# The third adjacency product in its own PSUM bank, directly behind the first

## The diff under test

A table `AGG_BANK` gives the third adjacency product bank 6 in place of bank 7, where the third product with W is written later. Its call in `step` moves from behind `experts(g, 3, 0)` to directly behind `aggregate(0, one)`, ahead of `bias(g)`. The waits are changed with the banks: the second product waits for the split of the first, the third for `finish` of the graph before, and the third product with W for the readout of the third adjacency product. The order of the other engines stays.

```diff
+AGG_BANK = (7, 7, 6)
...
             def hi_agg(l, g, keep=True):
                 act.wait_ge(sem(f"agg{l}_done"), g.n + 1)
                 wait_from(act, sem(f"sup{l}_done"), g.n)
-                high = nc.scalar.copy(aT_hi[l][:, :], bank[7][:, 0:D])
+                high = nc.scalar.copy(aT_hi[l][:, :], bank[AGG_BANK[l]][:, 0:D])
                 if not keep:
                     high.then_inc(sem("aT0_hi"), 1)
                 else:
                     wait_from(act, sem(f"aT{l}_split"), g.n)
-                    nc.scalar.copy(aT[l][:, :], bank[7][:, 0:D]).then_inc(sem(f"aT{l}_kept"), 1)
+                    nc.scalar.copy(aT[l][:, :], bank[AGG_BANK[l]][:, 0:D]).then_inc(sem(f"aT{l}_kept"), 1)
...
                 elif l == 1:
                     pe.wait_ge(sem("hid0_ready"), g.n + 1)
-                    wait_from(pe, sem("aT2_kept"), g.n)
+                    pe.wait_ge(sem("aT0_split"), g.n + 1)
                 else:
                     pe.wait_ge(sem("hid1_ready"), g.n + 1)
-                    nxt = g.n + 2
-                    pe.wait_ge(sem("aT0_split"), min(nxt, B) if isinstance(nxt, int) else nxt)
+                    wait_from(pe, sem("x3_ready"), g.n)
                 src = xn[1] if l == 0 else hid[l - 1]
                 for c in range(KD):
-                    last = nc.tensor.matmul(bank[7][:, c * P:(c + 1) * P], src[:, c * P:(c + 1) * P],
+                    last = nc.tensor.matmul(bank[AGG_BANK[l]][:, c * P:(c + 1) * P], src[:, c * P:(c + 1) * P],
                                             adjTs[g.par][:, :], start=True, stop=True)
...
                 else:
-                    wait_from(pe, sem("x3_ready"), g.n)
+                    pe.wait_ge(sem("aT2_kept"), g.n + 1)
                 to = bank[SUPPORT_BANK[l]][:, 0:D]
...
                 if b1:
                     aggregate(0, one)
+                if b2:
+                    aggregate(2, two)
                 bias(g)
                 experts(g, 2, 1)
                 experts(g, 3, 0)
-                if b2:
-                    aggregate(2, two)
                 if nxt:
                     gate(new)
```

## What the kernel has to compute

```python
x = x + L0_gnn(layernorm(x), adj, nodemask, Wqk, Wv)        # attention over the nodes of a graph
x = x + L0_ffn(layernorm(x), W_gate, b_gate, ..., W_exp)    # 8 dense experts, weighted by a gate
x = x + L1_gnn(layernorm(x), adj, W1, b1, W2, b2, W3, b3)   # below
x = x + L1_ffn(layernorm(x), expert_weights, expert_indices, w1, w2)   # routed experts, top 2 of 8

def gcn_layer(x, adj, W, b):
    return adj @ (x @ W) + b
def L1_gnn(x, adj, W1, b1, W2, b2, W3, b3):
    x = relu(gcn_layer(x, adj, W1, b1))
    x = relu(gcn_layer(x, adj, W2, b2))
    return gcn_layer(x, adj, W3, b3)
```

## Where the time went without the edit

| | |
|---|---|
| median of 3 runs | 1185.19 us (1184.21 to 1188.05) |
| the profiled execution, its own time | 1186.65 us |
| its span in the profile | 1184.5 us |
| TensorE matmul busy | 1119.9 us (95%) |
| TensorE weight load busy (overlaps matmul) | 983.4 us (83%) |
| VectorE busy | 899.8 us (76%) |
| ScalarE busy | 574.4 us (48%) |
| GpSimd busy | 634.9 us (54%) |

### Its profile

How to read it: one execution, slowest core, us unless ns; L and a number is a source line. 1 busy time by engine, 2 the same in 40 slices (tenths; PEclk the granted TensorE clock), 3 DMA queues, 4 the chain that set the end, 5 groups by cost and what they waited for, 6 DMA issues and landing times.

```text
span 1184.5 us, 28326 instructions
## 1 busy us (share of the span) xinstructions
PE 1119.9 (95%) x7123; PEld 983.4 (83%) x7123; DVE 899.8 (76%) x2584; ACT 574.4 (48%) x1571; POOL 634.9 (54%) x960
## 2 busy tenths in 40 slices
PE   3889995999999979999999999999999999999996
PEld 2666674788888879999999998888888888888885
DVE  6687774888888875777777765888888888888882
ACT  2566663334334456767677673433343333433332
POOL 3353331366666555777767662455555555555432
PEclk8999997999999999999999999999999999999996
DMA  6556654122222216666666652122221222212100
GB/s 168 173 192 216 218 171 162 30 74 73 69 73 73 90 49 203 198 217 218 218 217 198 220 172 77 43 69 69 73 69 62 69 69 73 69 62 69 51 21 20
DMA packets 129952, 137.83 MB, mean 116 GB/s; under 512 B 15773, under 2 KB 121721, under 8 KB 129913
## 3 DMA queue, kind: packets, MB, share of 16 engines
q1 hardware_dynamic: 126840, 128.99, 34.7%
q0 software_dynamic: 3072, 8.39, 2.0%
HBM read 98.02 MB, written 39.32 MB: 116 GB/s over the span
## 4 chain that ended last, share of the span: by engine, by line
PE 74%; DVE 10%; issue 8%; POOL 3%; ACT 2%; DMA 1%; DVEq 1%; SPq 0%; POOLq 0%; ACTq 0%
PE bank L88 20%; PE bank L89 19%; PE bank L90 19%; PE bank L1489 6%; PE bank L1404 2%; DVE msplit L1297 2%; PE bank L1506 2%; DVE msplit L1290 1%; PE bank L1390 1%; PE bank L1471 1%; PE bank L1444 1%; DVE xn L342 1%; DVE even L1192 1%; POOL rstd L335 1%; PE bank L1433 1%
## 5 line engine op out<-in xcount | busy, mean ns | idle before, releaser
L88 PE MATMUL bank<-wsplit,xT_lo 128*128 128x512 f32 x512 | 209.2, 409 | 1.4 <-ACT my L908 1.4
L599 POOL TENSOR_TENSOR aT_lo<-aT,aT_hi 128x256 fp32r<-128x256 f32 x128 | 96.1, 751 | 210.7 <-ACT aT L829 210.7
L89 PE MATMUL bank<-wsplit,xT_hi 128*128 128x512 f32 x512 | 203.2, 397 | 0.0
L90 PE MATMUL bank<-wsplit,xT_hi 128*128 128x512 f32 x512 | 202.2, 395 | 0.0
L824 ACT CAST aT_hi<-bank 128x256 fp32r<-128x256 f32 x192 | 71.5, 373 | 227.6 <-PE bank L1489 226.9
L680 POOL TENSOR_TENSOR h_lo<-hf,h_hi 128x512 fp32r<-128x512 f32 x92 | 159.4, 1759 | 34.6 <-ACT hf L903 34.2
L1192 DVE SCALAR_TENSOR_TENSOR even<-bank,gw,even 128x256 f32<-128x256 f32 x320 | 153.7, 480 | 9.0 <-PE bank L90 2.7
L90 PEld LDWEIGHTS bank<-wsplit,xT_hi 128*128 128x128 f32 x512 | 96.4, 188 | 23.8
L88 PE MATMUL bank<-mT_hi,msplit 128*128 128x256 f32 x368 | 106.5, 289 | 6.5 <-issue 4.6
L88 PE MATMUL bank<-gnn_hi,aT_lo 128*128 128x256 f32 x384 | 110.5, 288 | 1.6 <-POOL aT_lo L599 1.5
L90 PE MATMUL bank<-gnn_hi,aT_hi 128*128 128x256 f32 x384 | 109.3, 285 | 0.0
(11 more groups left out here) (193 smaller groups left out, 3221.0 us busy)
## 6 DMA issues: line engine op xcount, KB each, us to landing
wraw<-in_L_ffn_w_dram SPq DMA_DIRECT2D x46, 1024.0 KB, 5.4
kept<-st SPq DMA_DIRECT2D x64, 192.0 KB, 1.9
xa<-in_x_dram SPq DMA_DIRECT2D x64, 128.0 KB, 2.1
vin<-kept SPq DMA_DIRECT2D x64, 128.0 KB, 2.1
xin<-in_x_dram SPq DMA_DIRECT2D x64, 128.0 KB, 2.2
out_dram<-xo SPq DMA_DIRECT2D x64, 128.0 KB
routed_x<-zeros SPq DMA_DIRECT2D x23, 256.0 KB, 2.2
mx<-routed_x SPq DMA_DIRECT2D x23, 256.0 KB, 2.7
```

Source lines behind the costliest of these rows:

```text
L88: pe.matmul(out, lhs_lo, rhs_hi, start=first, stop=False)
L89: pe.matmul(out, lhs_hi, rhs_lo, start=False, stop=False)
L90: return pe.matmul(out, lhs_hi, rhs_hi, start=False, stop=last)
L599: nc.gpsimd.tensor_tensor(aT_lo[l][:, :], aT[l][:, :], aT_hi[l][:, :].bitcast(F32), ALU.subtract).then_inc(sem(f"aT{l}_split"), 1)
```

## Timing with the edit

The kernel now needs 0.98% less time.

With the change the kernel takes 1173.76 us (median of 6 runs, 1173.57 to 1176.32) against 1185.38 us before (6 runs, 1184.21 to 1188.05): ratio 0.9902, 95% interval 0.9892 to 0.9912. That is 11.6 us less, four times the forecast gain and outside the range. The profiled execution took 1174.55 us.

A forecast was written before the change was run, and what follows sets the result against it. TensorE was taken to bound the kernel in the graph loops, running its fixed order nearly without gaps. About -2.0 us in the loop and -0.8 us at the end gave 1185.2 - 2.8 = 1182.4 us, range 1179.0 to 1186.3 us.

The forecast's parts named there:

- the forecast gain: Whole kernel: 2.8 us less, from 1185.2 to 1182.4 us; chance of faster by over 0.3% was 0.28.
- The step that failed: Graph loop: the bias product's 2.4 us of waits for the turned gate weights should vanish, about -2.0 us.
- The slack of VectorE: Graph loop: expert product behind the bias and its vector work come about 0.39 us later; vector engine's slack absorbs this.
- No new wait at the third product: Graph loop: bank 6 and the second hidden layer are ready 0.65 us or more before the moved product starts.
- The tail: Kernel's end: the third product's own 0.85 us hides in the 1.01 us wait for the first's split, -0.8 us.

## Afterwards

### Why the prediction was wrong: the wait was sized from the wrong count

**The main cause of the measured 11.6 us** is one wait in the loop. The bias product stood directly behind the first adjacency product and waited there for VectorE to split the turned gate weights. The moved product now fills that time. In the profiles the loop steps (1 to 20 and 22 to 62) lose 2.24 + 4.60 = 6.8 us of the 12.1 us between the spans. In the second half of the loop every other step is a long one, behind a step in which VectorE also sums the routed rows. Two runs show it from both sides. With the bias product alone moved one expert product later, in the kernel before, the time fell by 6.3 us, the same loop steps by 6.5 us in the profile, and the long steps from 10.94 to 10.66 us. With the third product back at its old place but in its new bank, the long steps were back at 10.94 us, and steps 22 to 62 at 436.38 us against 436.33 us before and 431.73 us after.

**The step that failed** is the size of this term. The prediction named the wait and said that it should vanish, and that held. It took 2.4 us (13 instances) for it from the matmul's line in the list of waits of TensorE, and rounded down to 2.0 us. That line counts from the modelled end of the matmul in front, which here lies 0.3 us behind the moment when the next could start, and the weight load of the same product has a line of its own, with another 7.3 us in 23 instances. The view of the bias product's own line gave the sum, 9.7 us in 36 instances, before the change and 0.4 us in 2 after. The starts give about the same: where nothing holds it, the bias product starts 0.36 us behind the adjacency product, and in the long steps it started 0.86 us behind it. The prediction rests on one step of the first half, where it was 0.39 us; the long steps of the second half don't enter it. Of the 9.7 us, about 3.3 us came back as a longer wait of the first adjacency product (4.7 us against 1.4 us), so that the loop gained 6.8 us and not 9 or more.

**The slack of VectorE**, which the prediction expected to take up the later start of the expert product behind the bias, did so in the common steps (10.20 us) and not in the long steps. One step earlier, VectorE's work on the third expert product came later, since that product now ends later. Its lines in that step before, and then after:

```profile
821.93 0.48 DVE L1192 SCALAR_TENSOR_TENSOR even<-bank,gw,even 128x256 f32<-128x256 f32 x1
...
823.33 0.17 DVE L1145 SCALAR_TENSOR_TENSOR gpart<-bank,gate_bias 128x9 f32<-128x9 f32 x1 [0.19 <-PE bank L1447]
```
```profile
818.68 0.48 DVE L1193 SCALAR_TENSOR_TENSOR even<-bank,gw,even 128x256 f32<-128x256 f32 x1 [0.53 <-PE bank L91]
...
819.80 0.15 DVE L1146 SCALAR_TENSOR_TENSOR gpart<-bank,gate_bias 128x9 f32<-128x9 f32 x1
```

Counted from the step's start (816.41 and 812.71 us) the first moved from 5.52 to 5.97 us and the gate's first operation from 6.92 to 7.09 us: the idle time in front of it took up part of the 0.45 us, 0.17 us went on. What follows on VectorE runs 0.15 to 0.17 us later, up to the normalised rows that the first adjacency product needs (they start 13.75 us behind the start of that step before and 13.90 us after); TensorE's transposes and that product now start 0.61 us apart instead of 0.43 us. So a long step no longer loses 0.49 us at the bias product, but loses 0.18 us more ahead of the adjacency product and 0.08 us behind it (the next product starts 0.52 us later there, 0.44 us in a common step); that leaves about the 0.27 us by which it fell.

**No new wait at the third product**, as predicted: in a common step of the first half it started 0.44 us behind the first, with bank 6 free 0.9 us earlier. The bank has a part only in allowing this place; with the bank and its waits alone, the product at its old place, the loop was unchanged.

**The tail** was forecast at -0.8 us, because the third product would run inside the wait of 1.01 us for the split of the first, and came out at -4.5 us in the profiles. The dependency (the third product's wait for the split of the first) is worth 1.2 us: the change and the change with the tail's old wait put back took 15.0 and 16.2 us for the same last stretch, with the clock falling late in both. The prediction counted only the third product's own 0.85 us, read where the clock was already at half. The third product's result also reaches GpSimd's split earlier, and the third product with W, which needs that split, starts 2.71 us (1161.35 - 1158.64) instead of 3.88 us (1162.43 - 1158.55) behind the first adjacency product. Its first line with the change and then with the wait put back:

```profile
1161.35 0.38 PE L89 MATMUL bank<-gnn_hi,aT_lo 128*128 128x256 f32 x1
```
```profile
1162.43 0.38 PE L89 MATMUL bank<-gnn_hi,aT_lo 128*128 128x256 f32 x1 [0.71 <-POOL aT_lo L600]
```

The rest is TensorE's granted clock. These lines are that last stretch before and after, with the granted clock behind the busy times of the five engines:

```profile
1165.30:1184.50 19.20, 10.69 (x42) 9.01 (x42) 1.58 (x4) 3.28 (x10) 2.90 (x4) 0.51 0.06 20
```
```profile
1157.40:1172.40 15.00, 7.12 (x42) 5.87 (x42) 1.56 (x4) 3.24 (x10) 2.90 (x4) 0.79 0.07 26
```

The same 42 matmuls are busy for 10.69 us where the clock was at half (1.2 GHz) nearly throughout, and 7.12 us where it held at 2.4 GHz until shortly before the last products. This part doesn't belong to the change for certain. With the old wait in place the clock fell early in two profiled executions (the kernel before, and the change with the wait put back) and late in two others (the bias product moved alone, and the change with the wait put back, again); without the wait it fell late in all three, and so it did where unread matmuls filled the wait. In the kernel before, the wait can't be what brought it down. The clock there was at 1.00 for all but 0.14 us of the microsecond from 1165 to 1166 and at half from then on, so it fell at about 1165.9 us. The first adjacency product was still busy by the profile (1165.33 + 0.76 = 1166.09 us). Where nothing holds it, as after the change, the third product starts 0.55 us behind the first, which would be 1165.88 us here, so the time lost to the wait lies behind the fall:

```profile
1165.33 0.76 PE L1489 MATMUL bank<-adjTs,xn 128*128 128x128 f32 x4 [0.25 <-DVE xn L342]
1167.10 1.20 PE L1489 MATMUL bank<-adjTs,hid 128*128 128x128 f32 x4 [1.01 <-DVE aT_lo L1133]
```
```profile
1165.00:1166.00 1.00, 0.75 (x5) 0.52 (x4) 0.61 (x2) 0.38 (x1) 0.25 (x1) 0.93 0.00 0
1166.00:1167.00 1.00, 0.09 (x1) 0.00 (x0) 0.42 (x1) 0.37 (x1) 0.48 (x1) 0.50 0.38 131
```

So of the 4.2 us by which these two stretches differ, all but about 1.2 us is the moment of the fall. Timed side by side, the wait costs 1177.46 - 1175.01 = 2.4 us by the medians, the 1.2 us of the dependency and about as much again. Whether the wait makes an early fall likelier stays open: filling it with unread matmuls didn't change the time by more than its interval.

The Trainium skill, "TensorE: Matmul & The Clock Gate", section "What's actually happening", says of the rise at a kernel's start that one kernel runs a different number of matmuls at the low clock from run to run. The runs here were not compared on that rise. For the fall near the end the two executions of one kernel, 19.0 and 16.2 us for the same last stretch, show such a difference.

**What is left.** The loop's 6.8 us and the tail's 2.4 us make 9.2 us of the 11.6 us (10.4 to 12.8 us by the interval). The other 2.4 us (1.2 to 3.6 us) are not traced to the change. Outside the loop, where the clock falls at borders between stages, single executions differ by as much: in the eight profiles the stretch up to step 1 takes 212.7 to 213.9 us, and the one with the routed experts 295.9 to 298.0 us. With the third product put back at its old place, and the new bank and tail kept, the kernel was 1.9 us faster than before (1.2 to 3.4 us), which fits the 2.4 us of the tail; moving the bias product alone, which changes only the loop, gained 6.3 us (4.2 to 8.1 us).

### What to carry to other kernels

Size a wait by start-to-start times against an unhindered instance of the same pair of instructions, or by the view of the one line, before trusting one row of the list of waits: here the matmul's row said 2.4 us, the line with its weight load 9.7 us, and covering the wait gave 6.8 us. Compare the lengths of all steps first and read one of the long kind, since a step from the quiet half says nothing about the others. And when independent work of the right size lies further down a nearly full engine, put it between the producer and the instruction that waits; moving the waiting instruction later did nearly the same here (6.3 us) without a second bank.

### What the runs showed of the hardware that was not expected

The granted clock of TensorE was worth more in this short serial tail than the removed wait: the same 42 matmuls and waits took 16.2 or 19.0 us in two executions of one kernel, 2.8 us apart, on two chips, where the dependency is worth 1.2 us. Before it fell, the longest idle time that the timeline gives for TensorE's matmuls in the tail was 1.54 us, in the early case as in the late one, so the longest idle time alone didn't tell which would come.
